# Low maxima kept on chip, values loaded by batch, first rows of two attention stages loaded in pieces

**Trace summary.** The page is one execution under the profiler, slowest core; times in us unless marked ns, Lnnn a source line. Parts: engine busy times, 40 slices in busy tenths (PEclk is TensorE's granted clock), DMA queues, the critical chain, the costliest instruction groups (busy, mean ns, idle before and its releaser), DMA issues. The chain is left out here.

```text
span 2878.1 us, 60829 instructions
## 1 busy us (share of the span) xinstructions
PE 2599.3 (90%) x22340; PEld 1356.0 (47%) x22404; DVE 2138.8 (74%) x6715; ACT 1701.8 (59%) x2375; POOL 488.5 (17%) x1075
## 2 busy tenths in 40 slices
PE   6957777776999699999999999999999999999688
PEld 5844555565998523333333333333333333333278
DVE  5657777764665498888888888888888888888056
ACT  6943444453666427667666667666666666666533
POOL 4641111114554400000000000000000000000043
PEclk9978899898999869999999999999999999999899
DMA  7778888867774650220221122022022022000384
GB/s 239 258 224 170 195 185 181 190 127 225 219 215 138 201 110 6 62 62 20 45 62 45 19 62 58 7 62 59 6 62 62 19 45 62 14 7 10 82 249 144
DMA packets 289473, 302.78 MB, mean 105 GB/s; under 512 B 133268, under 2 KB 243128, under 8 KB 289144
## 3 DMA queue, kind: packets, MB, share of 16 engines
q1 hardware_dynamic: 289176, 298.90, 41.0%
HBM read 193.16 MB, written 105.66 MB: 104 GB/s over the span
## 5 line engine op out<-in xcount | busy, mean ns | idle before, releaser
L964 ACT ACTIVATE causal_probs<-causal_s_bank 128x1024 f32<-128x1024 f32 (+3 forms) x1280 | 1087.0, 893 | 483.7 <-PE causal_s_bank L885 333.2
L1029 DVE TENSOR_REDUCE causal_part<-causal_m_bank 128x1 f32<-128x512 f32 x1536 | 972.5, 684 | 131.5 <-PE causal_m_bank L935 124.6
L935 PE MATMUL causal_m_bank<-causal_KA,causal_QA 96*128 96x512 bf16 (+3 forms) x2560 | 778.0, 357 | 33.6 <-DMA causal_KA<-k_parts 25.4
L885 PE MATMUL causal_s_bank<-causal_QA,causal_KA 99*128 99x512 bf16 (+3 forms) x2560 | 706.5, 348 | 4.3 <-DMA causal_QA<-low_maxima 2.2
L914 PE MATMUL causal_o_bank<-causal_probs,causal_V 128*17 128x512 f32 (+3 forms) x5120 | 591.9, 534 | 0.4 <-ACT causal_probs L964 0.4
L1025 DVE CUSTOM_DVE_ANT_0 causal_junk<-causal_m_bank,causal_mask_q 128x128 bf16<-128x128 f32 (+3 forms) x1024 | 445.9, 486 | 99.8 <-PE causal_m_bank L935 95.6
L935 PEld LDWEIGHTS causal_m_bank<-causal_KA,causal_QA 96*128 96x128 bf16 x2560 | 204.0, 97 | 666.7 <-DVE causal_part L1029 325.0
L1016 DVE CUSTOM_DVE_ANT_0 window_junk<-window_m_bank,window_mask_q 128x192 bf16<-128x192 f32 x1024 | 294.3, 352 | 110.6 <-PE window_m_bank L931 106.8
L885 PEld LDWEIGHTS causal_s_bank<-causal_QA,causal_KA 99*128 99x128 bf16 x2560 | 241.9, 98 | 189.7 <-ACT causal_probs L964 21.0
L1059 POOL TENSOR_SCALAR causal_neg<-causal_top 128x16 f32<-128x16 f32 x64 | 16.2, 253 | 1573.7 <-DVE causal_top L1036 1573.7
L964 ACT ACTIVATE window_probs<-window_s_bank 128x1024 f32<-128x1024 f32 x128 | 130.5, 1023 | 172.4 <-PE window_s_bank L880 172.4
(11 more groups left out here) (159 smaller groups left out, 2850.6 us busy)
## 6 DMA issues: line engine op xcount, KB each, us to landing
window_QA<-q_parts SPq DMA_DIRECT2D x96, 256.0 KB, 5.2
window_KA<-k_parts SPq DMA_DIRECT2D x96, 256.0 KB, 5.3
causal_QA<-q_parts SPq DMA_DIRECT2D x96, 256.0 KB, 5.2
causal_KA<-k_parts SPq DMA_DIRECT2D x96, 256.0 KB, 5.6
window_V<-values SPq DMA_DIRECT2D x32, 544.0 KB, 8.2
q_parts<-first_parts SPq DMA_DIRECT2D x32, 384.0 KB, 2.9
k_parts<-first_parts SPq DMA_DIRECT2D x32, 384.0 KB, 2.9
q_parts<-middle_parts SPq DMA_DIRECT2D x32, 384.0 KB, 2.8
```

Of the source, the lines that this page charges most:

```text
L885: last = pe.matmul(bank[:, off:GW], KA[0:ROWS + PARTS, buf, j, PAD + kb * P:PAD + (kb + 1) * P], QA[0:ROWS + PARTS, buf, j, PAD + g * GW + ...
L935: last = pe.matmul(bank[:, h * n:(h + 1) * n], q_tile(t, j + h), KA[0:ROWS, buf, j + h, PAD + c * GW:PAD + c * GW + n], start=True, stop=True)
L964: act.activation(probs[:, n_pv % 2, 2 * half:2 * half + 2, off:GW], s_bank[:, n_half % 2, :, off:GW], ACT.Exp, scale=score_scale).then_inc ...
L1029: ins = dve.tensor_reduce(part[:, j, t, c:c + 1], bank[:, 0:n], AX, ALU.max)
```

**Timings so far.**

| | us |
|---|---|
| median of 3 runs (lowest, highest) | 2878.63 (2877.7, 2879.22) |
| the profiled execution, its span | 2879.87, 2878.1 |
| PE, DVE, ACT, POOL busy | 2599.3, 2138.8, 1701.8, 488.5 |
| window stage, first job to last second scores | 206.0 to 643.4 |
| causal stage, first job to last job | 1010.3 to 2659.6 |
| DMA packets under 512 B, of all | 133268 of 289473 |
| 400 to 425 us (window stage): PE, DVE, ACT, POOL busy, of 25 | 17.82, 17.34, 10.09, 3.53 |
| the same stretch: DMA share, GB/s | 0.89, 186 |

**Reference program.**

```python
scores = jnp.einsum('bhnqd,bhnkd->bhnqk', qb, kw) * scale     # stage "window"
attn = jax.nn.softmax(jnp.where(valid, scores, -jnp.inf), axis=-1)
out = jnp.einsum('bhnqk,bhnkd->bhnqd', attn, vw)
...
scores = jnp.einsum('bhqd,bhkd->bhqk', q, k) * DIM_K ** (-0.5)  # stage "causal"
attn = jax.nn.softmax(jnp.where(causal_mask, m_inf, scores), axis=-1)
out = jnp.einsum('bhqk,bhkd->bhqd', attn, v)
...
x = x + attn_a(layernorm(x)); x = x + ffn(layernorm(x))
x = x + attn_b(layernorm(x)); x = x + ffn(layernorm(x))
```

**Modification.**

- The turn of the low maxima is done with four small matmuls and gives 12 rows (3 parts x 4 heads) by 512 queries on partitions 96 to 107. ScalarE copies them, and GpSimd copies them on into Q's rows 96 to 107, for each of the four heads. The two DMAs and the DRAM tensor are gone. K's rows 96 to 107 hold ones for the head's own three rows and zeros for the others; they come from a constant (`own_top`) once for each buffer, in place of three memsets. GpSimd starts on a group only when it has placed the one before.
- V is loaded once for each batch of four steps, all 16 heads, in four pieces (272 floats of each row): in the window stage into one buffer, each piece as the last step of a batch has used it; in the causal stage into the other of two.
- For step 0 of both attention stages Q and K come as 1152 columns and then the rest, Q on the queue of before and K on ScalarE's queue. One mask is loaded and converted on ScalarE in place of VectorE.

```diff
+TOPS = 3 * HG
+TOP_ROWS = slice(6 * D, 6 * D + 3 * HG)
...
+    own_top = np.zeros((PARTS, HG, HG, S // 2), np.uint32)
+    for j in range(HG):
+        own_top[:, j, j] = 0x3F803F80
...
+        V_BUFS = 1 if windows else 2
         OUTS = HG + 1
-        V = m.sb("V", [P, BUFS, VT, HG, VW])
+        V = m.sb("V", [P, V_BUFS, VT, H, VW])
...
-        neg = m.sb("neg", [P, HG, TG])
-        rest = m.sb("rest", [P, HG, TG])
-        top_parts = m.sb("top_parts", [P, 2, PARTS, HG, TG], BF16)
-        low = m.sb("low", [PARTS * HG * TG, LOWS, P], BF16)
+        neg = m.sb("neg", [P, TG, HG])
+        rest = m.sb("rest", [P, TG, HG])
+        top_parts = m.sb("top_parts", [P, 2, TG, PARTS, HG], BF16)
+        low = m.sb("low", [P, LOWS, GW], BF16)
...
+        EARLY = S // 2 + P
+
+        def load(queue, step, buf, arrived, operands=(0, 1), first=0, end=S):
 
             for which in operands:
                 blocks, dst = ((Q_BLOCKS, QA), (K_BLOCKS, KA))[which]
                 for i, part in enumerate(blocks):
-                    src = scr["qk"][which].rearrange("o h d p s -> (o h) d p s")[step * HG:(step + 1) * HG, :, part, :]
-                    sp.dma_start(dst[i:ROWS:len(blocks), buf, :, PAD:PAD + S],
-                                 src.rearrange("j d s -> d j s")).then_inc(arrived, 16)
-
-        def load_v(sp, step, buf, arrived):
-
-            src = scr["v"].rearrange("s (t c) -> s t c", t=STEPS)[:, step]
-
+                    src = scr["qk"][which].rearrange("o h d p s -> (o h) d p s")[step * HG:(step + 1) * HG, :, part, first:end]
+                    queue.dma_start(dst[i:ROWS:len(blocks), buf, :, PAD + first:PAD + end],
+                                    src.rearrange("j d s -> d j s")).then_inc(arrived, 16)
+
+        def load_v(sp, batch, g):
+
+            src = scr["v"].rearrange("s (b c) -> s b c", b=B)[:, batch]
+            if batch:
+                sp.wait_ge(v_in[g], 16 * V_LOADS * batch)
+            tiles = VT // QG
             for i, first in enumerate((0, WQ) if windows else (PAD,)):
-                dst = V[:, buf, i:VT:2] if windows else V[:, buf]
-                sp.dma_start(dst.rearrange("p u j c -> p u (j c)"),
-                             src[first:first + S].rearrange("(u p) c -> p u c", p=P)).then_inc(arrived, 16)
-
+                dst = V[:, batch % V_BUFS, g * tiles + i:(g + 1) * tiles:V_LOADS]
+                first += g * GW
+                sp.dma_start(dst.rearrange("p u h c -> p u (h c)"),
+                             src[first:first + GW].rearrange("(u p) c -> p u c", p=P)).then_inc(v_in[g], 16)
+
+        def next_values(n):
+
+            v = n - LEAD - 1
+            if windows:
+                return [(v // U // NG + 1, v % U, v + 1)] if 0 <= v < (STEPS - NG) * U and v // U % NG == NG - 1 else []
+            return [(v // U // NG + 1, g, v // U * U) for g in range(QG)
+                    ] if 0 <= v < (STEPS - NG) * U and v % (NG * U) == 0 else []
...
-                n_low = 0
-
-                def fetch(n):
-
-                    k, g = n // QG, n % QG
-                    sp.wait_ge(low_kept[n % LOWS], 16 * (n // LOWS + 1))
-                    sp.dma_start(QA[ROWS:ROWS + PARTS, k % BUFS, :, PAD + g * GW:PAD + (g + 1) * GW],
-                                 scr["low"][n % (BUFS * QG)]).then_inc(low_in[k % BUFS][g], 16)
-
...
-                if windows:
-                    sp.dma_start(mask_f, con["win_k"]).then_inc(set_in, 16)
-                    sp.dma_start(mask_q[:].rearrange("p a n -> p (a n)"), con["win_q"]).then_inc(set_in, 16)
-                else:
-                    sp.dma_start(mask_f, con["causal_kq"]).then_inc(set_in, 16)
-                    sp.dma_start(mask_q[:], con["causal_q"]).then_inc(set_in, 16)
-                load(sp, 0, 0, qk_in[0])
+                load(sp, 0, 0, qk_first, (0,), end=EARLY)
+                sp.dma_start(mask_q[:].rearrange("p a n -> p (a n)") if windows else mask_q[:],
+                             con["win_q" if windows else "causal_q"]).then_inc(mask_q_in, 16)
+                load(sp, 0, 0, qk_in[0], (0,), first=EARLY)
+                for buf in range(BUFS):
+                    sp.dma_start(KA[TOP_ROWS, buf, :, PAD:PAD + S], con["own_top"].bitcast(BF16)).then_inc(own_in, 16)
+                load_v(sp, 0, 0)
                 sp.wait_ge(qk_in[0], 16 * ROW_LOADS)
                 load(sp, 1, 1, qk_in[1])
-                load_v(sp, 0, 0, v_in[0])
+                for g in range(1, QG):
+                    load_v(sp, 0, g)
                 for n, k, u in slots():
+                    for batch, g, done in next_values(n):
+                        if done:
+                            sp.wait_ge(pv_done, done)
+                        load_v(sp, batch, g)
 
                     if u == 0 and 0 < k < STEPS:
 
                         sp.wait_ge(s_done, 2 * k * U)
-                        if k >= 2:
-                            sp.wait_ge(pv_done, (k - 1) * U)
                     if u < 2 and 0 <= k < STEPS - 2:
                         load(sp, k + 2, (k + 2) % BUFS, qk_in[(k + 2) % BUFS], operands=(u,))
-                    if u == 2 and 0 <= k < STEPS - 1:
-                        load_v(sp, k + 1, (k + 1) % BUFS, v_in[(k + 1) % BUFS])
-                    for _ in turned_in(n):
-
-                        sp.wait_ge(low_done, n_low + 1)
-                        sp.dma_start(scr["low"][n_low % (BUFS * QG)].rearrange("r j (t q) -> (r j t) q", t=TG),
-                                     low[:, n_low % LOWS, :]).then_inc(low_kept[n_low % LOWS], 16)
-                        n_low += 1
-                    for x, g in turned_in(n - 1):
-                        fetch(x * QG + g)
                     for k, g in copied_in(n):
...
 
-                        pe.wait_ge(low_in[buf][g], 16 * arrivals(k))
-                    if half == 0 and u == 0 and k < BUFS:
+                        pe.wait_ge(low_in, k * QG + g + 1)
+                    if half == 0 and u == 0 and not k:
                         pe.wait_ge(mask_set, 1)
-                        pe.wait_ge(ones_set[k], 1)
+                        pe.wait_ge(own_in, 16 * BUFS)
...
-                                last = pe.matmul(bank[:, n * WQ:(n + 1) * WQ], KA[0:ROWS + PARTS, buf, j, q0:q0 + P],
-                                                 QA[0:ROWS + PARTS, buf, j, PAD + q0:PAD + q0 + WQ],
+                                last = pe.matmul(bank[:, n * WQ:(n + 1) * WQ], KA[0:ROWS + TOPS, buf, j, q0:q0 + P],
+                                                 QA[0:ROWS + TOPS, buf, j, PAD + q0:PAD + q0 + WQ],
...
+                    first = u == last_unit.get(g - 1, -1) + 1
                     pe.wait_ge(exp_done, 2 * n_pv + 2)
-                    if u == 0:
-                        pe.wait_ge(v_in[buf], 16 * V_LOADS * arrivals(k))
-                    first = u == last_unit.get(g - 1, -1) + 1
+                    if first and k % NG == 0:
+                        pe.wait_ge(v_in[g], 16 * V_LOADS * (k // NG + 1))
...
-                    if i == 0:
+                    if i == 0 and not k:
+                        pe.wait_ge(qk_first, 16 * ROW_LOADS)
+                    if i == (group_jobs[1] if not k else 0):
                         pe.wait_ge(qk_in[buf], 16 * ROW_LOADS * arrivals(k))
...
-                        pe.matmul(bank_of(k, what, x)[0:PARTS * HG * TG, 0:P],
-                                  top_parts[:, n % 2].rearrange("p r j t -> p (r j t)"), w["ident_b"][:],
-                                  start=True, stop=True).then_inc(top_turned, 1)
+                        for t in range(TG):
+                            last = pe.matmul(bank_of(k, what, x)[TOP_ROWS, t * P:(t + 1) * P],
+                                             top_parts[:, n % 2, t].rearrange("p r j -> p (r j)"), w["ident_b"][:],
+                                             start=True, stop=True)
+                        last.then_inc(top_turned, 1)
 
             @block.scalar
             def _(act):
+                load(act, 0, 0, qk_first, (1,), end=EARLY)
+                load(act, 0, 0, qk_in[0], (1,), first=EARLY)
+                act.dma_start(mask_f, con["win_k" if windows else "causal_kq"]).then_inc(mask_k_in, 16)
+                act.wait_ge(mask_k_in, 16)
+                act.activation(mask_k[:].rearrange("p a n -> p (a n)") if windows else mask_k[:],
+                               mask_f, ACT.Copy).then_inc(mask_set, 1)
+                act.wait_ge(mask_set, 1)
                 n_half = n_pv = 0
...
                         if n >= LOWS:
-                            act.wait_ge(low_kept[n % LOWS], 16 * (n // LOWS))
-                        act.activation(low[:, n % LOWS, :], bank_of(k, "turn_top", g)[0:PARTS * HG * TG, 0:P],
+                            act.wait_ge(low_in, n - LOWS + 1)
+                        act.activation(low[TOP_ROWS, n % LOWS, :], bank_of(k, "turn_top", g)[TOP_ROWS, :],
                                        ACT.Copy).then_inc(low_done, 1)
...
```

(71 more changed lines are left out.)

**Effect.** Change in run time: -1.4%.

The changed kernel takes 2835.43 us (median of 4 runs, 2834.74 to 2843.16) against 2878.16 us for the kernel before beside it: a ratio of 0.9861, with a 95% interval of 0.9848 to 0.9873, that is 43 us less in the medians. The profiled execution took 2835.61 us, its span is 2833.8 us.

The account below looks back on a forecast made before the run. No engine is full in the window stage; TensorE waits for low maxima queued behind Q, K and V loads. Terms: -83 + 13 + 15 + 8 - 16 = -63, taken as -53: 2826 us, range 2792 to 2862.

Parts of the forecast that it names:

- the sign: Whole kernel: faster by over 0.2% at chance 0.87, within 0.2% at 0.03, slower at 0.10.
- 83 us of waits: Window stage: TensorE's waits for low maxima before the second scores, 83.1 us, can all go once off the DMA queue.
- GpSimd's loop: Window stage: place, splits, turn and ScalarE's copy loop in 5.0 to 5.4 us; 0.2 us in 64 slots, 13 us.
- 15 for V: Window stage: V in one buffer bunches 4.4 MB into one step per batch; queue falls behind at three crossings, 15 us.
- 8 for the causal stage: Causal stage: maxima already hidden; three more turning matmuls in 64 groups cost some 8 us.
- 16 for the earlier starts: Start of both attention stages: 1152 columns first, two queues, VectorE without memsets; about 8 us saved in each, 16 us.
- 10 more because not every wait is recovered: Whole sum: the fall of 63 us lowered to 53 because not every wait is recovered in full.
- The 5.25 us that the forecast took for such a slot: Window stage: length from scores to scores of a slot without the wait for low maxima, 5.25 us.
- The strongest way to be wrong: Window stage: GpSimd's copy at two-operand pace, loop about 7.5 us a slot over 64 slots, about 2900 us; slower 0.10.

**Why the prediction was right, and where it was off.**

**The main cause.** The kernel is faster because the low maxima no longer pass through the DMA queue. Before, each group's maxima made two hops of 12 KB behind the large loads of Q, K and V, and TensorE stood 83.1 us in the window stage for them. With that path put back in the changed kernel (V by batch and the pieces kept) it took 1.0067 of the time before in place of 0.9861, 59 us more, and TensorE stood 114.5 us for them; with the path on chip it stands for none. The forecast said this, and the sign and the range (2792 to 2862 us) held. Larger V packets were not the cause: with V loaded by step again the ratio is 0.9876, and its interval (0.9853 to 0.9900) holds the changed kernel's 0.9861. The first rows in pieces have a smaller part, 13 us by the kernel without them. The on-chip path alone, without the other two changes, was not run; with V by batch the waits through DRAM are longer than the 83.1 us before, so 59 us need not be what that path alone gives.

**The waits do not come back in full.** The forecast set 83 us of waits against 13 us for GpSimd's loop, 15 for V and 8 for the causal stage, added 16 for the earlier starts, and took off 10 more because not every wait is recovered: a fall of 53 us, to 2826 us. 43 came, to 2835.43. The miss lies in the window stage: from its first job to its last second scores 83.1 us of waits went and only 33.5 us were gained, so 49.6 us are missing. By the traces TensorE is busy for 332.5 of these 437.4 us before and for 335.6 of 403.9 after. It thus stands 104.9 us before and 68.3 after: 46.5 us of other waits came, 16.2 of them for K, and 3.1 us of busy time. The experiments and the slots (the work of one group; an undisturbed one takes 4.99 us before, 5.14 after) say what they are:

- *V, counted as 15 us for three changes of batch.* This is the term that was mis-sized. With the V loads of the later batches of the window stage left out the kernel took 0.9769 of the time before, 26 us less than with them, and the window stage was 31.9 us shorter. And the reason given was wrong in part: the cost is not that V is bunched. Loaded by step it costs as much, in small delays over many slots (summed, the time above 5.14 us a slot is 63.2 us, against 61.7 by batch). The stage moves these bytes through the same queue as Q, K and the outputs, however they are cut: 193 GB/s either way, 172 without the later V.
- *The change from the first step to the second, not counted.* The three slots there took 13.14, 4.99 and 4.99 us before and take 18.61, 6.34 and 9.56 after, 11.4 us more. The first job is earlier, the second step's K is not: its load is issued at 212.23 us, 209.67 before, and the constant rows of K and a first piece of V now go ahead of it in the queue. It had landed at 222.91 us before; after, TensorE stands 11.19 us for it, until 233.13. That these two loads are the reason is read from their order. With V by step, where no V goes ahead of it, TensorE still stood 7.48 us for it, so V is not all of the reason.
- *GpSimd's loop, counted as 0.2 us a slot, 13 us.* The size is near, the mechanism is not. A slot without waits grew from 4.99 to 5.14 us; 0.15 us in some 60 slots is 9 us. (The 5.25 us that the forecast took for such a slot is one in which the step changes.) GpSimd does not set it: its copy takes 1.89 us (2.3 estimated), and its splits end before TensorE asks for them in all but three of the 64 groups, which cost 2.6 us together.

```profile
301.07 0.22 POOL L1083 TENSOR_TENSOR window_top_parts<-window_rest,window_top_parts 128x16 bf16<-128x16 f32 x1
...
301.88 0.20 PEld L955 LDWEIGHTS window_m_bank<-ident_b,window_top_parts 128*12 128x12 bf16 x4 [0.16 <-DVE window_part L1025]
301.88 0.39 PE L955 MATMUL window_m_bank<-ident_b,window_top_parts 128*12 128x128 bf16 x4
...
302.31 0.59 ACT L994 ACTIVATE window_low<-window_m_bank 12x512 bf16<-12x512 f32 x1
...
302.96 1.89 POOL L1061 COPY window_QA<-window_low 12x2048 bf16<-12x2048 bf16 x1 [1.67 <-ACT window_low L994]
```

The splits end at 301.29 us and the turn starts at 301.88, released by VectorE. The four turning matmuls take 0.39 us where the one before took 0.24: that is the 0.15. An undisturbed slot, from turn to turn, before and then after (start and end, length, busy us of TensorE, its weight loads, VectorE, ScalarE, GpSimd, granted clock, DMA share, GB/s):

```profile
237.33:242.32 4.99, 4.61 (x116) 3.46 (x117) 4.76 (x34) 2.61 (x4) 1.08 (x5) 1.00 0.62 145
```

```profile
291.60:296.74 5.14, 4.76 (x120) 3.57 (x121) 4.84 (x34) 3.23 (x5) 2.99 (x6) 1.00 0.98 237
```

TensorE is busy 0.15 us longer and stands 0.38 us in both, so the slot is longer by what TensorE has to do more. GpSimd is busy for only 2.99 us of it.

Together 31.9 + 11.4 + 9 = 52 us, near the 49.6 us that are missing. The sum is no proof: the three overlap in part, and no run shows what the V loads cost in the kernel before, where the waits for the maxima may have covered them.

**The strongest way to be wrong,** a GpSimd copy at the pace of its two-operand instruction (4.7 us, slots of 7.5 us, about 2900 us in all), did not come: 2048 elements in 1.89 us are 0.92 ns each, near the memset's 0.84 and far from the 2.28 of the two-operand form. The Trainium skill's page "GPSIMD Engine Reference", section "3.1 Elementwise — side-by-side cycle accounting", puts 2.6 cycles an element beside GpSimd, calls that the floor of two inputs, and gives 1.8 as the best case of an unrolled loop and 1.03 for a body that a read or write port bounds (k ≤ 2); by its clock of 1.2 GHz these are 2.17, 1.5 and 0.86 ns, an estimate. The two-operand form here is near the first, and the copy of bf16 is near the last and well below the second.

**The start of both stages, 16 us forecast.** The first job came 8.4 us earlier in the window stage, and the wait before the first causal job fell by 7.1 us, from 25.4 to 18.3. With whole loads, and both masks, on one queue again the kernel took 13 us more; of 11.2 us at the first window job only 4.9 reached the end of that stage, and the wait before the first causal job was 8.0 us longer. The Trainium skill's page "DMA: Bandwidth & Descriptors", section "Issuing engines are not separate DMA queues", says that DMAs of several issuing engines run on the same 16 DMA engines, and that issuing on several saves only the time to initiate them. The trace agrees: from 200 to 225 us the DMA share is 1.07, at 212 GB/s, and the load that waits for all of the first rows is issued at 208.38 us, against 208.73 with whole loads on one queue.

**The causal stage, 8 us of cost forecast.** It grew from 1689.8 to 1695.9 us from first job to last second scores. In four kernels with the on-chip path (changed, V by step, no later V, whole loads) it takes 1694.7 to 1696.0 us, and with the maxima through DRAM 1690.1, so the 6 us belong to that path. Nothing was gained there, since the stage had waited only 2.2 us for the maxima.

**What to carry to other kernels.**

A small transfer that stands behind large ones in a queue waits for them: here 12 KB in and 12 KB back cost TensorE up to 6.6 us at a time and 83.1 in all. If it feeds the engine that bounds the stage, keep it on chip before enlarging packets elsewhere. Its wait is not all profit: it may cover the load of the queue itself, so run the kernel with the other loads left out to see how much of it can be had. Loading the first rows first helps only as far as the second step's rows come earlier too: here the first job came 11.2 us earlier than with whole loads, and the second step's K 3.3 us (233.13 against 236.41).

**What the hardware showed that was not expected.**

- GpSimd copied 12 x 2048 bf16 in 1887 to 1889 ns in every one of 128 instances, in both stages.
- While mostly V pieces with rows of 1088 bytes were under way (324 to 330 us) the core moved 353 GB/s at a share of 1.07; with mostly K, in packets of 4096 bytes, just before (318 to 324 us), 228 GB/s at 1.05.
- A stall is longer than its wait: TensorE stood from 323.95 to 327.44 us and was busy for 2.56 of the 6 us from 324 to 330. The granted clock was 0.73 there and 0.50 of full (1.2 GHz) from 330 to 336 us, and the first matmuls with the mask, at 328.38 and 329.25 us, took 0.63 and 0.61 us, where the one at 318.19 took 0.38. The Trainium skill's page "TensorE: Matmul & The Clock Gate", section "What's actually happening", says that the throttled state is the default and that activity releases it; the trace agrees, with 0.91 from 336 to 342 us after TensorE was busy for 4.64 of the 6 us before.
